# Cross-attention and FFN, two layers: scores of the first attention by single heads, exponentials of 512, maxima on three ring slots

## The edit

The ring of maxima gets three slots on five banks: two banks of S, two of A, one of A. The scores go through the two banks of S that are left, one head to a bank; ScalarE takes four exponentials of 512 columns in a step in place of two of 1024; PE's step is cut into four parts, each the score of one head and a share of the step's ring fills, and then the values. The number of score, value and maximum matmuls is the same.

```diff
-        def ring_bank(e):
-            return 2 if e % 2 else 0
+        ring_banks = (S4[:, 2:4, :], T4[:, 0:2, :], T4[:, 2:3, :])
+        SLOTS = len(ring_banks)
...
-                banks = min(1 if len(ring) % 2 else 2, UBANKS - at)
+                banks = min(1 if len(ring) % SLOTS == SLOTS - 1 else 2, UBANKS - at)
...
-                        for half in range(2):
-                            k = 2 * (WT * n + t) + half
-                            act.wait_ge(wscores, k + 1)
-                            if k >= PBUF:
-                                act.wait_ge(wpv, k // 2 - PBUF // 2 + 1)
-                            nc.scalar.activation(wp[:, k % PBUF, :], S[:, half, :], ACT.Exp, scale=1.0 / SCORE)\
-                                .then_inc(wexp, 1)
+                        T = WT * n + t
+                        for j in range(4):
+                            act.wait_ge(wscores, 4 * T + j + 1)
+                            if j == 0 and 2 * T >= PBUF:
+                                act.wait_ge(wpv, T - PBUF // 2 + 1)
+                            nc.scalar.activation(wp[:, (2 * T + j // 2) % PBUF, (j % 2) * 512:(j % 2 + 1) * 512],
+                                                 S4[:, j % 2, :], ACT.Exp, scale=1.0 / SCORE).then_inc(wexp, 1)
...
-                    if e >= 2:
-                        pe.wait_ge(ring_free, e - 1)
-                    b = ring_bank(e)
+                    if e >= SLOTS:
+                        pe.wait_ge(ring_free, e - SLOTS + 1)
+                    o = ring_banks[e % SLOTS]
...
-                def wscore(T):
+                def wscore(T, j):
 
                     n, t = T // WT, T % WT
-                    if t == 0:
+                    k = 4 * T + j
+                    if t == 0 and j == 0:
                         pe.wait_ge(ring_free, t_event[n] + 1)
-                    for half in range(2):
-                        k = 2 * T + half
-                        if k >= 2:
-                            pe.wait_ge(wexp, k - 1)
-                        for j in (2 * half, 2 * half + 1):
-                            last = nc.tensor.matmul(S[:, half, (j % 2) * 512:(j % 2 + 1) * 512],
-                                                    wks[strip(j), n // 2, P * t:P * (t + 1)],
-                                                    qs[strip(j), n // 2, (n % 2) * 512:(n % 2 + 1) * 512],
-                                                    start=True, stop=True)
-                        last.then_inc(wscores, 1)
+                    if k >= 2:
+                        pe.wait_ge(wexp, k - 1)
+                    nc.tensor.matmul(S4[:, j % 2, :], wks[strip(j), n // 2, P * t:P * (t + 1)],
+                                     qs[strip(j), n // 2, (n % 2) * 512:(n % 2 + 1) * 512],
+                                     start=True, stop=True).then_inc(wscores, 1)
...
-                    pe.wait_ge(wexp, 2 * T + 2)
+                    pe.wait_ge(wexp, 4 * T + 4)
...
-                wscore(0)
+                wscore(0, 0)
+                wscore(0, 1)
...
-                        if WT * n + t + 1 < WT * UNITS:
-                            wscore(WT * n + t + 1)
-                        for e in range(first + count * min(t, steps) // steps, first + count * min(t + 1, steps) // steps):
-                            fill(e)
-                        wvalues(WT * n + t)
+                        T = WT * n + t
+                        start = first + count * min(t, steps) // steps
+                        part = [start + (first + count * min(t + 1, steps) // steps - start) * i // 4 for i in range(5)]
+                        for i in range(4):
+                            if i < 2:
+                                wscore(T, 2 + i)
+                            elif T + 1 < WT * UNITS:
+                                wscore(T + 1, i - 2)
+                            for e in range(part[i], part[i + 1]):
+                                fill(e)
+                        wvalues(T)
```

More of the change, by code:

```diff
@@ L903, in fill @@
                             q = 4 * (n % 2) + qt
-                            last = nc.tensor.matmul(T4[:, b + i - at, 0:WCK], wqz[:, n // 2 % QZ, j, P * q:P * (q + 1)],
+                            last = nc.tensor.matmul(o[:, i - at, 0:WCK], wqz[:, n // 2 % QZ, j, P * q:P * (q + 1)],
                                                     wks[:, n // 2, WCK * kc:WCK * (kc + 1)], start=True, stop=True)
@@ L908, in fill @@
                         for t in range(4):
-                            last = nc.tensor.transpose(T4[:, b, P * t:P * (t + 1)], wmaxsel[:, t, :], ident)
+                            last = nc.tensor.transpose(o[:, 0, P * t:P * (t + 1)], wmaxsel[:, t, :], ident)
                     else:
@@ L912, in fill @@
                         for t in range(4):
-                            last = nc.tensor.transpose(T4[:, b, P * t:P * (t + 1)], wacc[:, n % 2, P * t:P * (t + 1)],
+                            last = nc.tensor.transpose(o[:, 0, P * t:P * (t + 1)], wacc[:, n % 2, P * t:P * (t + 1)],
                                                        ident)
                     last.then_inc(ring_full, 1)
-                def wscore(T):
+                def wscore(T, j):
                     n, t = T // WT, T % WT
-                    if t == 0:
+                    k = 4 * T + j
+                    if t == 0 and j == 0:
                         pe.wait_ge(ring_free, t_event[n] + 1)
-                    for half in range(2):
-                        k = 2 * T + half
-                        if k >= 2:
-                            pe.wait_ge(wexp, k - 1)
-                        for j in (2 * half, 2 * half + 1):
-                            last = nc.tensor.matmul(S[:, half, (j % 2) * 512:(j % 2 + 1) * 512],
-                                                    wks[strip(j), n // 2, P * t:P * (t + 1)],
-                                                    qs[strip(j), n // 2, (n % 2) * 512:(n % 2 + 1) * 512],
-                                                    start=True, stop=True)
-                        last.then_inc(wscores, 1)
+                    if k >= 2:
[3 more added lines that the diff above has]
+                                     start=True, stop=True).then_inc(wscores, 1)
                 def wvalues(T):
@@ L1379, in drain @@
                     kind, n, at, banks = ring[e]
-                    b = ring_bank(e)
+                    bank = ring_banks[e % SLOTS]
                     dve.wait_ge(ring_full, e + 1)
                     if kind == "max":
-                        src = T4[:, b:b + 2, 0:WCK] if banks == 2 else T4[:, b, 0:WCK]
+                        src = bank[:, 0:2, 0:WCK] if banks == 2 else bank[:, 0, 0:WCK]
                         nc.vector.tensor_reduce(wmp[:, n % 2, at:at + banks], src, AX.X, ALU.max).then_inc(ring_free, 1)
@@ L1396, in drain @@
                         q = qs[:, n // 2, (n % 2) * 512:(n % 2 + 1) * 512]
-                        nc.vector.tensor_tensor(q, T4[:, b, :], q, ALU.add).then_inc(ring_free, 1)
+                        nc.vector.tensor_tensor(q, bank[:, 0, :], q, ALU.add).then_inc(ring_free, 1)
                     else:
                         dve.wait_ge(ring_free, e)
-                        o = T4[:, b, :].rearrange("p (t j w) -> p t j w", t=4, j=4)
+                        o = bank[:, 0, :].rearrange("p (t j w) -> p t j w", t=4, j=4)
                         step(nc.vector.tensor_scalar(wrec.rearrange("p (t j) -> p t j", j=4), o[:, :, :, W0], SA, None,
```

## What the kernel has to compute

```python
q = _heads(x_q @ Wq.T + bq); k = _heads(x_k @ Wk.T + bk); v = _heads(x_v @ Wv.T + bv)
scores = jnp.einsum('bhqw,bhkw->bhqk', q, k) / np.sqrt(W)      # H = 16, W = 8
scores = scores - 10000.0 * (1.0 - m)
p = jax.nn.softmax(scores, axis=-1)
h = jnp.einsum('bhqk,bhkw->bhqw', p, v)
```

## Baseline

| what | before |
|---|---|
| median time | 2255.18 us |
| profiled execution, its own time | 2253.59 us |
| its span | 2251.8 us |
| PE busy | 1907.7 us (85%) |
| DVE busy | 1886.4 us (84%) |
| ACT busy | 1610.7 us (72%) |
| maxima alone, ahead of the first exponential | 131.8 to 188.3 us |
| the 104 steps, first to last exponential | 188.3 to 515.1 us |

### Profiler output for the unedited kernel

The page is one execution under the profiler, slowest core; times in us unless marked ns, Lnnn a source line. Parts: engine busy times, 40 slices in busy tenths (PEclk is TensorE's granted clock), DMA queues, the critical chain, the costliest instruction groups (busy, mean ns, idle before and its releaser), DMA issues.

```text
span 2251.8 us, 63580 instructions
## 1 busy us (share of the span) xinstructions
PE 1907.7 (85%) x28767; PEld 1104.6 (49%) x28767; DVE 1886.4 (84%) x1977; ACT 1610.7 (72%) x1610; POOL 44.7 (2%) x25
## 2 busy tenths in 40 slices
PE   1577777783685999999999999999999999999986
PEld 0211221211343566666666666666666666666664
DVE  6877877746787888998998998898899899899965
ACT  2313555572344888888888888888888888889970
POOL 0300000004000000000000000000000000000000
PEclk9757999996797999999999999999999999999997
DMA  4000000001010000000000000000000000000000
GB/s 147 0 0 1 1 1 1 1 1 64 15 48 1 2 2 3 2 3 2 2 2 2 2 2 2 3 2 2 2 2 2 2 2 2 2 3 3 2 2 10
DMA packets 8439, 19.82 MB, mean 9 GB/s; under 512 B 1250, under 2 KB 5892, under 8 KB 7916
## 3 DMA queue, kind: packets, MB, share of 16 engines
q1 hardware_dynamic: 7480, 11.53, 1.7%
q10 hardware_dynamic: 692, 4.24, 0.5%
HBM read 15.24 MB, written 0.52 MB: 7 GB/s over the span
## 4 chain that ended last, share of the span: by engine, by line
PE 51%; ACT 21%; DVE 20%; issue 7%; DMA 1%; DVEq 1%; SPq 0%; ACTq 0%
PE S L1149 18%; ACT probs L784 7%; ACT arena L784 6%; DVE probs L1384 5%; PE A L1166 5%; PE A L904 4%; PE A L940 4%; PE A L1170 4%; PE A L1168 4%; ACT arena L782 3%; ACT arena L787 3%; DVE xhat L1698 2%; PE A L818 1%; PE A L1083 1%; DVE arena L1695 1%
## 5 line engine op out<-in xcount | busy, mean ns | idle before, releaser
L1149 PE MATMUL S<-arena 64*128 64x512 f16 x4896 | 633.1, 378 | 50.0 <-ACT arena L784 14.2
L1695 DVE SCALAR_TENSOR_TENSOR arena<-arena 128x2048 f16<-128x2048 f32 x204 | 467.5, 2292 | 95.0 <-ACT arena L787 95.0
L1166 PEld LDWEIGHTS A<-arena 128*128 128x128 bf16 x4896 | 444.8, 98 | 98.5 <-issue 70.2
L1166 PE MATMUL A<-arena 128*128 128x65 f16 x4896 | 478.5, 193 | 5.9 <-DVE xhat L1698 4.5
L1168 PE MATMUL A<-arena 128*128 128x64 f16 x4896 | 476.6, 192 | 0.0
L1168 PEld LDWEIGHTS A<-arena 128*128 128x128 bf16 x4896 | 447.6, 98 | 5.9
L782 ACT ACTIVATE arena<-S 128x1024 f32<-128x1024 f32 x408 | 396.1, 1024 | 25.6 <-PE S L1149 15.5
L787 ACT ACTIVATE arena<-arena 128x2048 f32<-128x2048 f32 x204 | 390.0, 1912 | 6.5
L1149 PEld LDWEIGHTS S<-arena 64*128 64x128 f16 x4896 | 190.8, 94 | 326.9 <-ACT probs L784 74.4
L634 ACT ACTIVATE arena<-S 128x1024 f32<-128x1024 f32 x208 | 200.7, 1023 | 170.8 <-PE S L927 170.8
L1384 DVE TENSOR_REDUCE probs<-A 128x1 f32<-128x416 f32 (+1 forms) x338 | 260.6, 809 | 73.5 <-PE A L904 67.1
(11 more groups left out here) (234 smaller groups left out, 2444.1 us busy)
## 6 DMA issues: line engine op xcount, KB each, us to landing
arena<-in_ctx_t ACTq DMA_DIRECT2D x1, 3328.0 KB, 15.4
arena<-in_ew SPq DMA_DIRECT2D x16, 193.0 KB, 2.4
arena<-in_w SPq DMA_DIRECT2D x1, 2560.0 KB, 9.2
probs<-in_w ACTq DMA_DIRECT2D x1, 576.0 KB, 4.3
xres<-in_x SPq DMA_DIRECT2D x1, 512.0 KB, 5.9
arena<-in_wo SPq DMA_DIRECT2D x1, 512.0 KB, 3.6
arena<-in_we SPq DMA_DIRECT2D x1, 512.0 KB, 4.7
out_x<-xres SPq DMA_DIRECT2D x1, 512.0 KB, 3.2
```

Source lines behind the costliest of these rows:

```text
L1149: last = nc.tensor.matmul(S4[:, 2 * half + a, :], k[rows, keys], q[rows, p % 2, n], start=(i == 0), stop=(i == 2))
L1166: nc.tensor.matmul(o, p_hi, v1[:, t, a, D1:VW], start=(t == 0 and q % 3 == 0 and a == 0), stop=False, skip_group_check=True)
L1695: nc.vector.scalar_tensor_tensor(out=plow1[g % 2], in0=w, scalar=EXP_LO, in1=hi, op0=ALU.max, op1=ALU.subtract).then_inc(low_done, 1)
```

## Forecast, written ahead of the run

Three stretches had different limits: the ring alone, then one chain through PE and VectorE, then ScalarE without a gap. Terms -11 - 15 + 14 = -12 us, taken a little smaller for handshake waits, gave 2245 us, range 2232 to 2266.

## Measured

Change in run time: +1.8%.

| what | before | after |
|---|---|---|
| median of 4 runs | 2254.43 us | 2294.04 us |
| ratio | | 1.0177, 95% interval 1.0159 to 1.0194 |
| profiled execution, its own time | 2253.59 us | 2295.76 us |
| its span | 2251.8 us | 2294.0 us |
| maxima alone, until the first exponential starts | 188.3 us | 173.0 us |

The change made the kernel slower by 1.8%. Of the 42.2 us that the span grew, -15.3 us lie ahead of the steps, +22.3 us in the 88 steps with ring fills, +33.2 us in the last 16 steps, and 2 us in everything else.

A forecast was written before the change was run, and what follows sets the result against it.

The forecast's parts named there:

- Ahead of the steps: Maxima alone, before the steps: a third slot lets PE fill while VectorE drains, removing its idle time; -11 us.
- 27 turns of 0.47 us: Ahead of the steps: some 80 banks in turns of three, VectorE idle 0.47 us in each; -12 us, say -11.
- The steps with fills: First 88 steps: reductions leave the chain, 3.34 to 3.12 us a step, plus 4 us for copying accumulators; -15 us.
- The new chain: Steps with fills: exponential's end, score 0.2, fill 0.35, values 0.99, score to ScalarE 0.45, two exponentials; about 3.1 us.
- The last 16 steps: No fills: with two heads of scores held, ScalarE runs dry during values; 2.75 us a step against 1.9, +14 us.
- The rival forecast: Single scores nearer 0.35 us and handshakes make fill steps 3.45 us; +10 +4 +14 -11, about 2272 us; slower 0.22.

## Review

### Why the prediction was wrong

The forecast was 2245 us, 0.4% faster; the kernel became 1.8% slower, 2294.0 us against 2254.4. **The main cause is the way PE sends its scores: those of four heads, which took it 0.33 us in a row, were taken apart and set between ring fills, where each takes 0.32 us or more.** In the 88 steps with fills PE's busy time rose from 229.6 us of 294 to 295.0 us of 316 with as many matmuls. With four score banks, a ring of three one-bank slots and 512-wide exponentials, the single scores took 2294.8 us; with only the order put back to four in a row, the same kernel took 2234.5 us. With the two score banks of the change that order is no way out: all fills of a step behind its four scores took 2336.2 us. So it is the two banks given to the ring that leave only single scores or waits. In the last 16 steps, which have no fills, the cost is another: the waits that two banks bring, and the clock.

- **Ahead of the steps: -11 us were forecast (27 turns of 0.47 us alone make 12.7), -15.3 us measured.** The mechanism was right: with a third slot VectorE reduces without a break, busy for 40.9 of 41 us where it had been for 44.4 of 56. The first exponential starts at 173.0, before at 188.3 us.
- **The steps with fills: -15 us were forecast, +22.3 us measured. This is the step that failed.** It was right that the reductions would leave the chain and that PE and ScalarE would form a new one. The new chain was drawn up wrongly: one single score of about 0.2 us, one fill of 0.35 and two exponentials were put in it, 3.12 us in all. Measured are two single scores (0.39 and 0.32 us), two groups of two fills (0.46 each) and one exponential: 0.59 exponential, 0.05, score 0.39, fills 0.46, score 0.32, fills 0.46, values 0.99, pair of scores 0.37, in all 3.62 us. The scores are 0.5 us more than forecast, the fills 0.57 us more, the exponential that is not there 0.5 us less. The chain runs through the exponential of the third score, not of the fourth, and then a longer stretch of PE. The rows of the kernel before had both numbers: their fills of 0.47 and 0.53 us are two matmuls each, and the 0.33 us of scores are four matmuls of which one alone lasts 0.385 us. The four ran side by side, each in 32 rows of the array. The Trainium skill says this on its page "TensorE: Matmul & The Clock Gate" (Part 3, packing small matmuls): tiles in different row groups run concurrently, for which it gives 3.07 times the speed with four. The trace agrees that they run side by side: four take 0.33 us, and one alone between fills 0.32 us.
- **A change of shape has a price.** A fill that is followed by another takes 0.18 us (0.46 for two, less 0.28), one followed by a score 0.28 us, in the kernel with four score banks and single scores. The Trainium skill, "TensorEngine Tiling (Array Packing)", under "Key Properties", says that "Changing tiling mode (not just tile) drains the TensorE"; the trace agrees in that such a change costs about 0.1 us here. How the 0.32 us of a lone score divide between its own streaming and this change, no run here separates.
- **The last 16 steps: +14 us were forecast, +33.2 us measured.** The step was sized well, 2.75 us forecast and 2.87 measured at full clock, against 1.9 before; that is 15.5 us of the loss. What was missing is the clock. PE, which no longer had its scores ready, was busy for 4.17 of 6 us from 490 to 496 us; then the granted clock fell from 0.99 to 0.50, the step grew to 4.18 us, and it stayed so to the end. Some 14 steps of 1.31 us more make 18 us, by estimate. The kernel before had a fall at the same place as well, where PE waits for the last maxima (0.57 from 484 to 488 us), but PE was busy for all of these 4 us, the clock came back, and with PE busy for 24.5 of the next 28 us it stayed at 1.00. With three matmuls for nothing added to each of the last 16 steps of the changed kernel, the clock fell all the same, but came back after 12 us, and the kernel took 2273.4 in place of 2294.0 us.
- **The rival forecast, slower at 2272 us, had the right mechanism in part.** It named a single score nearer 0.35 than 0.2 us and gave a step of 3.45 us. The step came to 3.59 us on average, 8 us more than this rival had for the stretch; the larger part of its gap to 2294 us is the last 16 steps, 19 us more, most of it the clock.
- **The waits that two score banks bring** are real, and in the steps with fills mostly hidden. With all fills of a step behind its four scores, the changed kernel took 2336.2 us; with two scores, part of the fills, two scores and the other fills it took 2293.6 us, no better than the change. The four banks alone, under the order of the change, didn't help either (2294.8 us): bank count and order have to be put back together.
- **The part that pays is the third slot.** The kernel before with nothing but three ring slots of one bank took 2231.7 us, ratio 0.990 (0.9883 to 0.9916); there the two reductions that PE still waits for make up 1.1 us of a chain of 3.14.

### What to carry to other kernels

Before matmuls that use part of the array's rows are moved apart, read the row of a single one: the group may cost what one of them costs. Win buffers for a waiting engine without taking them from the one that feeds the whole chain: three slots of one bank within the ring's own banks gave 1%, while the kernel that took two more banks from the scores lost 1.8%. Count the matmuls behind each number of a chain before a new chain is added up from them. And where a change gives PE more idle time in a stage, put a second term for the clock into the forecast of that stage.

### What the runs showed of the hardware that was not expected

- The granted clock fell without one long idle time of PE. In the kernel before it was down at 484 us, when PE had just idled for 1.72 us, up to 483.81. In the kernel after, PE idled once for 1.45 us up to 490.36 us, where the last maxima are reduced, and then for 0.69 us a step until the fall at 496 us. With all fills of a step behind its four scores, PE was busy for 31 to 33 us in each 40 us of the steps with fills; the clock was 1.00 in most of these stretches, 0.96 from 320 to 360 us and 0.87 from 360 to 400 us.
- In the kernel after, once at 0.50, it stayed there for the 61 us that were left, though PE was by the profile busy for 50.9 of them, each matmul being longer. With three matmuls added to each of the last steps it was back at 1.00 from 510 to 520 us, where PE was busy for 9.5 of 10 us.
- Four exponentials of 512 columns from PSUM take 2.07 to 2.16 us in a row, and 17 took 8.50 us in the kernel with four score banks and scores in a row; two of 1024 take 1.94 us. Each starts before the one ahead of it has ended by its record of 0.60 us, so the single durations overstate the cost.
